# The search for the two largest gates of the known tokens: by GpSimd alone, in three rounds of neighbouring pairs, in place of VectorE's four maxima

## What was changed

VectorE's maxima go, with their buffer and both semaphores. GpSimd finds the place of the largest itself. A round takes neighbours in pairs, writes to `sides` for each pair whether the first is not smaller (1, 0) or is (0, 1), multiplies the pair by that and adds both, which leaves the larger. Three rounds take 8 gates to 1; the third needs no value, only its sides. Then the sides are multiplied back down (`path`) to one 1 among 8. For the second choice four times the first is taken off, and the same is done again. Where gates are equal the first in a pair wins. The first choice runs in the place where the first two comparisons ran, rounds one and two of the second where the third was, and the rest in `known_gates`.

```diff
@@ -190,7 +189,9 @@
         v_units = early("v_units", [P, 2 * PAIR_SLOTS, E * PD])
         attn_rows = early("attn_rows", [P, 2, D])
         attn_g, attn_b = attn_rows[:, 0, :], attn_rows[:, 1, :]
-        largest = early("largest", [P, G])
+        sides = [early(f"sides_{n}", [P, G * n // 2, 2]) for n in (E, E // 2, E // 4)]
+        winners = [early(f"winners_{n}", [P, G * n, 1]) for n in (E // 2, E // 4)]
+        path = early("path", [P, G * E // 2])
         known_stats = early("known_stats", [P, STATS])
         known_moments = early("known_moments", [P, 2])
         known_rstd = early("known_rstd", [P, 1])
@@ -262,7 +263,7 @@
 
         names = """loaded loaded_late x_loaded consts
             known_v_mm known_v_exp known_gated known_var known_x1 known_x2 known_x2_mm known_xt known_xt_split
-            known_logits known_gate gates_held largest_found searched known_unit_mm known_unit known_values last_values
+            known_logits known_gate gates_held known_unit_mm known_unit known_values last_values
             var rstd dve_own pool_own
             f_ready f_transposed fT_ready q_mm q_ready signs_ready q_padded prev_mm prev_ready v0_mm v0_ready
             max_ready e_ready c_ready c_kept col_mm col_ready vT_mm v_moved base_mm base_ready further_mm further_ready tok_mm tok_ready v_tok_ready v_stored
@@ -531,49 +532,47 @@
                 nc.gpsimd.tensor_tensor(XTlo[:, part], XTn[:, part], XThi[:, part].bitcast(F32), ALU.subtract)\
                     .then_inc(s["known_xt_split"], 1)
 
-            rank_all = rank[:].unsqueeze(1).to_broadcast([P, G, E])
-            gates_g, candidates_g, chosen_g, others_g = (x.rearrange("p (g e) -> p g e", e=E)
-                                                         for x in (gates, candidates, chosen, others))
-            largest_all = largest[:].unsqueeze(2).to_broadcast([P, G, E])
-
-            def found(t, i):
-
-                pool.wait_ge(s["largest_found"], 4 * t + i)
-
-            def searched(ins):
-                ins.then_inc(s["searched"], 1)
-
-            def equal(out_, x, y):
-
-                op(out_, x, y, ALU.subtract)
-                return nc.gpsimd.tensor_scalar(out_, out_, 0.0, None, ALU.is_equal)
-
-            def where_largest(x):
-
-                own.done(equal(candidates_g, x, largest_all))
-                searched(nc.gpsimd.tensor_tensor(candidates_g, candidates_g, rank_all, ALU.mult))
+            def by_two(x):
+                return x.rearrange("p (n two) -> p n two", two=2)
+
+            def sides_of(x, level):
+
+                first_wins, second_wins = (sides[level][:, :, i] for i in range(2))
+                op(first_wins, x[:, :, 0], x[:, :, 1], ALU.subtract)
+                own.done(nc.gpsimd.tensor_scalar(first_wins, first_wins, 0.0, None, ALU.is_ge))
+                op(second_wins, column(ones_kept[:], first_wins.shape[1]), first_wins, ALU.subtract)
+
+            def winners_of(x, level):
+
+                sides_of(x, level)
+                kept = by_two(candidates[:, 0:2 * x.shape[1]])
+                op(kept, x, sides[level][:], ALU.mult)
+                op(winners[level][:, :, 0], kept[:, :, 0], kept[:, :, 1], ALU.add)
+                return by_two(winners[level][:].rearrange("p n one -> p (n one)"))
+
+            def place_of_largest(x, out_):
+
+                sides_of(x, 2)
+                last = sides[2][:].rearrange("p n two -> p (n two)").unsqueeze(2).to_broadcast([P, G * E // 4, 2])
+                op(by_two(path[:]), sides[1][:], last, ALU.mult)
+                op(by_two(out_), sides[0][:], path[:].unsqueeze(2).to_broadcast([P, G * E // 2, 2]), ALU.mult)
 
             def hold_gates(t):
                 pool.wait_ge(s["known_gate"], 3 * t + 1)
                 nc.gpsimd.tensor_scalar(gates, gates, FAR, None, ALU.min).then_inc(s["gates_held"], 1)
 
-            def first_candidates(t):
-                found(t, 1)
-                where_largest(gates_g)
-
-            def without_first(t):
-                found(t, 2)
-                own.done(equal(chosen_g, largest_all, rank_all))
+            def first_choice(t):
+
+                pool.wait_ge(s["known_gate"], 3 * t + 3)
+                place_of_largest(winners_of(winners_of(by_two(gates), 0), 1), chosen)
                 op(others, chosen, column(const_four[:], G * E), ALU.mult)
-                searched(nc.gpsimd.tensor_tensor(others, gates, others, ALU.subtract))
-
-            def second_candidates(t):
-                found(t, 3)
-                where_largest(others_g)
+                op(others, gates, others, ALU.subtract)
+
+            def second_winners():
+                winners_of(winners_of(by_two(others), 0), 1)
 
             def known_gates(t):
-                found(t, 4)
-                own.done(equal(others_g, largest_all, rank_all))
+                place_of_largest(by_two(winners[1][:].rearrange("p n one -> p (n one)")), others)
                 op(chosen, chosen, others, ALU.add)
                 op(gv[:, t, :], chosen[:, 0:H * E], gates[:, 0:H * E], ALU.mult)
                 op(go[:, t, :], chosen[:, H * E:], gates[:, H * E:], ALU.mult)
@@ -600,7 +599,7 @@
                     elif j == 2:
                         hold_gates(t)
                     elif j == 3:
-                        second_candidates(t)
+                        second_winners()
                     elif j > UNITS_FROM:
                         known_values(t, 2 * (j - UNITS_FROM - 1))
                 for q, c in SPLITS.get(m, {}).items():
@@ -621,8 +620,7 @@
                     elif j == 1:
                         known_xt_split(t)
                     elif j == 2:
-                        first_candidates(t)
-                        without_first(t)
+                        first_choice(t)
                     elif j == 3:
                         known_gates(t)
                     elif j > UNITS_FROM and m + 1 < TILES:
@@ -1097,14 +1095,6 @@
             gates_g, candidates_g, chosen_g, others_g = (grouped(x) for x in (gates, candidates, chosen, others))
             rank_g = rank[:].unsqueeze(1).to_broadcast([P, G, E])
 
-            def known_largest(t, i):
-                if i:
-                    dve.wait_ge(s["searched"], 3 * t + i)
-                else:
-                    dve.wait_ge(s["known_gate"], 3 * t + 3)
-                nc.vector.tensor_reduce(largest[:], (gates_g, candidates_g, others_g, candidates_g)[i], AX, ALU.max)\
-                    .then_inc(s["largest_found"], 1)
-
             def known_moments_of(written):
                 own.written(written)
                 nc.vector.bn_aggr(known_moments[:], known_stats[:]).then_inc(s["known_var"], 1)
@@ -1132,8 +1122,6 @@
                         counted = statistics(x1n[:, t, :], "known_x1", t + 1)
                     if (j, u) in (X1_MOMENTS, X2_MOMENTS):
                         known_moments_of(counted)
-                    if (j, u) in LARGEST_AT:
-                        known_largest(t, LARGEST_AT.index((j, u)))
 
 
             def rotate(b, hp, part):
```

More of the change, by code:

```diff
@@ L89 @@
 LOGITS, GATE_EXP, GATE_LOG, GATE_SIGMOID = ((2, 4), (2, 5)), (2, 7), (2, 9), (2, 11)
-LARGEST_AT = ((2, 12), (3, 0), (3, 4), (3, 8))
 FIRST_PAIR_AT = (9, 14)
```

## The program it belongs to

```python
def step(buf, q_i):
    ki = jnp.concatenate([buf, jnp.zeros((B, 1, D))], axis=1)
    scores = jnp.einsum('bwd,d->bw', q_i[:, None, :] * ki, w2_w) + w2_b[0]
    alpha = jax.nn.softmax(scores, axis=1)
    v_i = jnp.einsum('bwd,bw->bd', ki, alpha)
    return jnp.concatenate([buf[:, 1:, :], v_i[:, None, :]], axis=1), v_i

def _gate(x, Wsel):
    s = jax.nn.sigmoid(jnp.einsum('bsd,hed->bhse', x, Wsel))
    _, idx = jax.lax.top_k(s, K)            # K = 2 of E = 8
    mask = jax.nn.one_hot(idx, E, dtype=s.dtype).sum(-2)
    return s * mask

gv = _gate(x, Wsel_v)
v = jnp.einsum('bsd,bhse,hedp->bhsp', x, gv, Wv)
go = _gate(x, Wsel_o)
return jnp.einsum('bhsp,bhse,hepd->bsd', o, go, Wo)
```

## Baseline

| | us |
|---|---|
| median of 3 runs | 698.21 (697.92 to 698.23) |
| the profiled execution | 698.19 |
| its span, slowest core (6) | 696.4 |
| the eight cores' spans | 694.1 to 696.4 |
| granted TensorE clock, all cores | 0.994 to 0.999 |
| busy over the span: DVE / PE / ACT / POOL | 641.0 / 582.6 / 531.6 / 311.1 |
| busy from 48 to 450 us (402 us): DVE / PE / ACT / POOL | 399.4 / 327.2 / 332.6 / 225.3 |
| chain that ended last, share by engine | DVE 58%, PE 35%, issue 3%, ACT 2%, POOL 2% |

### Profiler output for the unedited kernel

The page is one execution under the profiler, slowest core; times in us unless marked ns, Lnnn a source line. Parts: engine busy times, 40 slices in busy tenths (PEclk is TensorE's granted clock), DMA queues, the critical chain, the costliest instruction groups (busy, mean ns, idle before and its releaser), DMA issues.

```text
span 696.4 us, 18068 instructions; the slowest of 8 cores (694.1 to 696.4 us)
## 1 busy us (share of the span) xinstructions
PE 582.6 (84%) x3849; PEld 463.6 (67%) x3849; DVE 641.0 (92%) x5445; ACT 531.6 (76%) x2260; POOL 311.1 (45%) x586
## 2 busy tenths in 40 slices
PE   4466656899996689999668999888999999999996
PEld 2344434666664466666446666677899999999986
DVE  2799999999999999999999999978799899999866
ACT  2788888888887788888777888745777887887852
POOL 1444454657754355675535576406134224225001
PEclk9999999999999999999999999999999999999999
DMA  5122212000000000000000000040435546355410
GB/s 111 32 77 74 66 26 68 1 2 2 2 1 2 2 2 2 2 2 2 1 2 2 2 1 3 2 103 22 104 77 120 110 92 129 84 108 122 86 37 16
DMA packets 18060, 29.57 MB, mean 42 GB/s; under 512 B 1824, under 2 KB 5792, under 8 KB 17952
## 3 DMA queue, kind: packets, MB, share of 16 engines
q1 hardware_dynamic: 17952, 28.41, 18.1%
HBM read 27.88 MB, written 0.52 MB: 41 GB/s over the span
## 4 chain that ended last, share of the span: by engine, by line
DVE 58%; PE 35%; issue 3%; ACT 2%; POOL 2%; DMA 0%; POOLq 0%; DVEq 0%; ACTq 0%
DVE terms L1075 10%; DVE terms L1042 9%; DVE bank L1052 8%; PE bank L1699 8%; DVE k_scores L1067 8%; PE bank L1718 7%; DVE terms L1055 6%; DVE terms L1062 6%; PE bank L1368 5%; DVE coeffs L1080 4%; PE bank L1732 2%; PE bank L1731 2%; PE bank L1481 2%; PE bank L1532 2%; PE bank L1636 1%
## 5 line engine op out<-in xcount | busy, mean ns | idle before, releaser
L1461 PE MATMUL bank<-base_scores,raw 32*32 32x31 f32 (+15 forms) x896 | 131.0, 230 | 85.1 <-DVE raw L1062 69.9
L1461 PEld LDWEIGHTS bank<-base_scores,raw 32*32 32x32 f32 x896 | 79.1, 135 | 157.8 <-DVE raw L1062 141.4
L764 ACT ACTIVATE bank<-k_scores,shift 32x32 f32<-32x32 f32 x448 | 140.1, 313 | 53.2 <-DVE k_scores L1067 39.1
L773 ACT ACTIVATE k_scores<-bank,coeffs 32x31 f32<-32x31 f32 (+1 forms) x448 | 121.4, 271 | 16.0 <-PE bank L1461 5.8
L1075 DVE CUSTOM_DVE_ANT_0 terms<-k_scores,bank 32x32 f32<-32x32 f32 x446 | 113.4, 254 | 1.5 <-ACT k_scores L773 0.4
L1067 DVE SCALAR_TENSOR_TENSOR k_scores<-bank,score,shift 32x1 f32<-32x1 f32 x447 | 91.1, 204 | 0.0
L1042 DVE CUSTOM_DVE_ANT_0 terms<-k_scores,bank 32x32 f32<-32x32 f32 x447 | 88.8, 199 | 0.0
L1055 DVE CUSTOM_DVE_ANT_0 terms<-k_scores,bank 32x32 f32<-32x32 f32 x447 | 80.1, 179 | 0.0
L1062 DVE CUSTOM_DVE_ANT_0 terms<-coeffs,bank 32x32 f32<-32x32 f32 x448 | 76.3, 170 | 0.0
L1052 DVE RECIPROCAL bank<-bank 32x1 f32<-32x1 f32 x448 | 73.0, 163 | 1.4 <-ACT bank L764 1.2
L501 POOL TENSOR_TENSOR vm<-vm 128x256 f32<-128x256 f32 (+1 forms) x32 | 19.0, 593 | 115.5 <-DVE vm L1189 114.2
(11 more groups left out here) (264 smaller groups left out, 1718.8 us busy)
## 6 DMA issues: line engine op xcount, KB each, us to landing
gate_ring<-gates_dram SPq DMA_DIRECT2D x28, 512.0 KB, 6.8
wraw<-in_wsplit SPq DMA_DIRECT2D x21, 256.0 KB, 2.7
wo<-in_wo SPq DMA_DIRECT2D x16, 256.0 KB, 7.8
gate_ring<-gates_dram SPq DMA_DIRECT2D x4, 384.0 KB, 8.6
gate_ring<-gates_dram SPq DMA_DIRECT2D x4, 128.0 KB, 5.2
rows<-in_rows SPq DMA_DIRECT2D x1, 320.0 KB, 6.1
xs<-in_x SPq DMA_DIRECT2D x1, 256.0 KB, 3.2
w<-in_w SPq DMA_DIRECT2D x1, 256.0 KB, 7.7
```

The lines of the kernel that those rows point to most:

```text
L764: nc.scalar.activation(by_slot(e_row[n % 2]), row(m, u), ACT.Exp, bias=shift[:, n % 2:n % 2 + 1], scale=-1.0, accum_out=z_row[n % 2]).then ...
L773: nc.scalar.activation(key_block(m)[:, u, after(u):], column_bank[:, 0:ROWS - after(u)], ACT.Identity, scale=coeffs[:, m % 2, 1, c:c + 1]) ...
L1461: nc.tensor.matmul(column_bank[:, 0:ROWS - after(u)], raw[:, n % 4, 0:1].to_broadcast([KEYS, KEYS]), base_scores[:, m % 2, after(u):ROWS], ...
```

## On the chip

About level: a run takes 0.35% less time than it did.

| | before | after |
|---|---|---|
| median, us (6 runs each) | 698.22 (697.92 to 698.89) | 695.63 (695.46 to 696.35) |
| ratio, 95% interval | | 0.9965 (0.9955 to 0.9974) |
| the profiled execution | 698.19 | 695.57 |
| spans of the eight cores | 694.1 to 696.4 | 692.3 to 693.8 |
| DVE / POOL busy | 641.0 / 311.1 | 638.6 / 325.2 |

What follows compares the result with a forecast made beforehand. The prediction took VectorE as the scan's limit (busy 399.4 of 402 us). Nothing gained in the first search and 0.75 us in each other gave 698.2 - 0 - 2 x 0.75 = 696.7 us, range 694.9 to 699.3.

Steps and rivals of the forecast that it cites:

- A maximum costs 0.26 us of the scan, not its 0.40: VectorE in the scan: a step with a maximum lasts 1.21 us, an ordinary one 0.93, so each of twelve costs about 0.26.
- The length of the tournament: GpSimd's search: 128-wide comparison 0.53 us, rounds 2.9, 2.1 and 1.0 us, first choice 8.8 us, second choice's two rounds 5 us.
- The forecast's way to "slower": Stride-two operands dearer on GpSimd by 2 us a search, holding TensorE and VectorE in all three; about 700.5 us; slower 0.14.
- GpSimd comes late for the first 128 tokens: First search: diagonals at 136.3 us instead of 135.64; TensorE waits in order, wanted near 134.7, the scan's transposes behind it.
- This eats the whole gain of the first search: First 128 tokens: GpSimd's lateness, diagonals and then mean products, cancels the whole gain of about 1.25 us, leaving 0.
- What the change frees there: First search: the gain before any loss to GpSimd's lateness, about 1.25 us; over the whole scan 3.6 us at most.
- the one wait of VectorE for GpSimd: Scan: a single wait for GpSimd, 0.5 us, counted in the 3.6 us that the change frees at most.
- Some tenths of lateness in the second and third search: Second and third 128 tokens: no 1.25 us weight split between, GpSimd only some tenths late, about 0.75 us gain each remains.

## Afterwards

### Why the prediction was right, and where it was off

The forecast was 696.7 us, faster by 1.5 us, in a range from 694.9 to 699.3. Measured were 695.63 us, faster by 2.6 us, ratio 0.9965 (0.9955 to 0.9974). The direction and the mechanism held; the gain was undersized, in the first search above all.

Below, the length of a search is the time of the two scan tiles that hold it, from GpSimd's mean products to its mean products (medians of the eight cores). Before, the three searches took 32.29, 31.68 and 31.82 us, after the change 31.90, 30.87 and 30.86. The whole scan went from 415.99 to 413.76 us.

**The main cause.** In the scan VectorE is the limit (busy 399 of 402 us before), and the twelve maxima stood on it. With twelve maxima of the same size put back on VectorE in the changed kernel, tied to nothing, the kernel took 698.22 us, against 698.34 for the kernel before on the same chip, and its scan 415.67 us: 1.9 of the 2.2 us that the scan had gained were gone. With the maxima left out of the kernel before, and GpSimd's old comparisons kept, it took 695.00 us, and its scan 412.66 us: the maxima and the wait that came with them held the scan for 3.3 us. The tournament on GpSimd gives 1.1 us of that back (413.76 us), and 1.03 of them in the first of the three searches.

**A maximum costs 0.26 us of the scan, not its 0.40.** Nearly right. With maxima back on VectorE and nothing waiting for them, the second and third search took 31.71 and 31.83 us, without them 30.87 and 30.86: 0.84 and 0.97 us, 0.21 and 0.24 for each maximum. The two steps that the forecast compared, 1.21 and 0.93 us, are 0.28 apart; beside the step of 0.95 us that stands there after the change it is 0.26.

**The length of the tournament.** Right. The first choice was put at 8.8 us and took 8.75, the two rounds of the second choice were put at 5 and took 4.97; the 128-wide comparison was put at 0.53 us and took 0.54. The Trainium skill, "GPSIMD Engine Reference", section 7, has reads by GpSimd slow down where step times element size is over 8 bytes. Here the step is 2 elements of 4 bytes, so by that rule nothing would slow down, and the trace agrees: 394 and 398 ns for the operations that read every second element, against 453 ns for a product of the same size in order. The forecast's way to "slower" needed them dearer, and they were not.

**GpSimd comes late for the first 128 tokens.** Right in kind. GpSimd's two diagonals, for which TensorE waits, ended 11.6 us after the end of the mean products before them, where it had been 11.0 us; 11.7 was forecast. TensorE waited 1.19 us for them with the scan's product behind; the forecast's own times (wanted near 134.7 us, there at 136.3) made it 1.6.

**"This eats the whole gain of the first search."** This is the step that failed, by its size. The first search fell from 32.29 to 31.90 us. Two terms were off. What the change frees there was put at about 1.25 us; the forecast's own terms, four maxima at 0.26 and the one wait of VectorE for GpSimd, which stood in this search, give 1.5, and leaving the maxima out of the kernel before freed 1.42 (32.29 to 30.87). The wait, before, from 110 to 420 us (us in total, times, longest):

```profile
DVE largest L1105 <- POOL ln_tmp L554: 0.5, 1, 0.5
```

And what the lateness of GpSimd costs was put at that whole gain; it costs 1.03 us, since with the 1.26 us weight split moved a tile ahead, out of GpSimd's way, the search took 30.87 us. What is left is 0.39 us. With the four maxima back on VectorE the first search took 31.90 us as well: GpSimd sets its length, and not these maxima.

**Some tenths of lateness in the second and third search.** Right for GpSimd, wrong for the time. GpSimd reached the mean products there 0.43 us later than with the old comparisons and no maxima (16.00 us after those of the tile before, not 15.57), but nobody waited for it, and the search is the same 30.87 us. So nothing of the maxima's time was lost. That 0.75 us was forecast as left in each and 0.81 and 0.96 were measured is in part luck: the maxima were put too high and a loss was charged that was not there. It is close, though: of 2.4 us more of GpSimd's work in each search 2.2 came through, so the spare time is 0.2 us.

The three searches add up to 2.16 us and the scan as a whole to 2.2; the kernel gained 2.6, in an interval that reaches from 1.8 to 3.1 us. In the two profiled executions the 0.4 between them lie ahead of the scan: the slowest core of each reached its first mean products at 18.14 us before and at 17.65 after, while over the eight cores both kernels range from 17.7 to 18.2. That makes it spread of the cores and not a gain of the change, as far as one execution of each can say.

### What to carry to other kernels

Time taken off the limiting engine is a gain even if another engine works 14 us more, as long as that work fits into its pauses. Whether it fits is not read from the busy share (after the change GpSimd had 47%, and 2.4 us more a search cost 2.2 to 2.4 us each) but from the point where an in-order engine next waits for it: lay the new length beside the old from one such point to the next. A fixed piece of work that stands in between (here one weight split of 1.26 us) is a candidate to be moved, with a look at the transfer that feeds it: moving it here took 1.03 us off the search and 0.67 us off the scan, since on some cores its data were then waited for, and the kernel's time did not change (695.59 us).

### What the runs showed of the hardware

- GpSimd's comparison with a scalar, which has one input tile, is the dearer operation: 543, 372 and 288 ns for 128, 64 and 32 elements a partition, where a two-input subtraction took 394, 292 and 239 ns. The one-input minimum of 256 elements, 857 ns against 723 for a two-input addition or subtraction of as many, is dearer too. The Trainium skill, "GPSIMD Engine Reference", section 4.1, puts two-input operations on GpSimd at about twice VectorE's time and one-input ones at about line rate; of the two kinds on GpSimd the traces here show the one-input one as the slower, and the measurement decides.
- On one core in the profiled execution after, TensorE's granted clock was 0.50 (the 1.2 GHz level) through the scan, and the scan was not longer. The stretch of 150 us in the scan, on that core and on another with the full clock, by busy us and count of PE, PEld, DVE, ACT, POOL, then the clock:

```profile
200.00:350.00 150.00, 122.62 (x739) 87.70 (x739) 149.33 (x1743) 122.85 (x642) 87.15 (x197) 0.50 0.01 2
```

```profile
200.00:350.00 150.00, 122.92 (x736) 87.93 (x735) 149.32 (x1741) 122.93 (x644) 87.26 (x196) 1.00 0.01 2
```

The scan took 413.75 us on both cores. The scan's small products (L1449) have a median of 230 ns at either level, but the ends of matmuls are modelled in these traces. So either the scan does not feel this level, or the record of the clock on that core is not what the array ran at; the runs do not tell which.
